# An LSTM recurrence: the first half's gates split over two PSUM banks, with two sets of banks

### What does this kernel compute?

```python
def step(carry, xp):                     # xp: x @ W_ih.T + b_ih + b_hh, 1024 numbers
    h, c = carry
    gates = xp + h @ W_hh.T
    i, f, g, o = jnp.split(gates, 4, axis=-1)
    c = sigmoid(f) * c + sigmoid(i) * tanh(g)
    h = sigmoid(o) * tanh(c)
    return ((h, c), h)
_, hs = jax.lax.scan(step, (h0, c0), jnp.swapaxes(x_proj, 0, 1))
logits = jnp.einsum('bth,lh->btl', lstm_out, W_lin) + b_lin
g = argmax(logits, axis=-1)[..., None]
w = g * lstm_out
inc = jnp.cumsum(w, axis=1)
return 2.0 * lstm_out + (inc - w) * fw_att + (inc[:, -1:, :] - inc) * bw_att
```

### Which lines change?

Half 0 gets two banks: gates i and f in one, g and o in the other. Its products signal `ma` after i and f, and a new semaphore `mc` after g and o; ScalarE waits for `ma` ahead of the sigmoid of i and f, and for `mc` ahead of the tanh of g. Half 1 keeps one bank and one signal. A set of gates is thus three banks, and there are two sets in place of three sets of two; `turn` works one step ahead in place of two, in the same place of TensorE's list, and only one turn stands ahead of the first step. The ring of three buffers for the stored projections stays.

```diff
-        psg = ps_("psg", [P, 3, 2, 512])
+        psg = ps_("psg", [P, 2, 3, 512])
+        sums_at = lambda n, x, g: psg[:, n % 2, 2 if x else g // 2, (g if x else g % 2) * C:(g if x else g % 2) * C + C]
+        block_of = lambda n, b, m: psg[:, n % 2, b].rearrange("p (g c) -> p g c", g=4)[:, 0:m]
...
-                        if n >= 3:
-                            pe.wait_ge(S["oa"], n - 2)
-                            pe.wait_ge(S["ob"], n - 2)
+                        if n >= 2:
+                            pe.wait_ge(S["oa"], n - 1)
+                            pe.wait_ge(S["ob"], n - 1)
                         for x in range(2):
                             for g in range(4):
-                                mm = pe.matmul(psg[:, n % 3, x, g * C:(g + 1) * C], xr[:, n % RING, 4 * x + g], k.ident[:],
-                                               start=(g == 0), stop=(g == 3), is_transpose=True, skip_group_check=True)
+                                mm = pe.matmul(sums_at(n, x, g), xr[:, n % RING, 4 * x + g], k.ident[:],
+                                               start=(g == 0 or (x == 0 and g == 2)),
+                                               stop=(g == 3 or (x == 0 and g == 1)), is_transpose=True, skip_group_check=True)
...
                         pe.wait_ge(S["h1"], h)
-                        part_of(0, 1, range(4)).then_inc(S["ma"], 1)
+                        part_of(0, 1, range(2)).then_inc(S["ma"], 1)
+                        part_of(0, 1, range(2, 4)).then_inc(S["mc"], 1)
                         part_of(1, 0, range(EARLY, 4))
                         part_of(1, 1, range(4)).then_inc(S["mb"], 1)
...
                     turn(0)
-                    turn(1)
...
-                            if n + 2 < total:
-                                turn(n + 2)
+                            if n + 1 < total:
+                                turn(n + 1)
...
                         act.wait_ge(S["ma"], n + 1)
-                        act.activation(gate[0][:, 1:3], both(0)[:, 0:2], ACT.Sigmoid).then_inc(S["fa"], 1)
-                        act.activation(gate[0][:, 3], both(0)[:, 2], ACT.Tanh).then_inc(S["ga"], 1)
-                        act.activation(gate[0][:, 4], both(0)[:, 3], ACT.Sigmoid).then_inc(S["oa"], 1)
+                        act.activation(gate[0][:, 1:3], block_of(n, 0, 2), ACT.Sigmoid).then_inc(S["fa"], 1)
+                        act.wait_ge(S["mc"], n + 1)
+                        act.activation(gate[0][:, 3], block_of(n, 1, 2)[:, 0], ACT.Tanh).then_inc(S["ga"], 1)
+                        act.activation(gate[0][:, 4], block_of(n, 1, 2)[:, 1], ACT.Sigmoid).then_inc(S["oa"], 1)
```

More of the change, by code:

```diff
@@ L1877, in stage_lstm @@
     WARM, RING = 4, 3
-    nm = ("z", "r0", "r1", "r2", "tt", "ma", "mb", "fa", "fb", "ga", "gb", "oa", "ob",
+    nm = ("z", "r0", "r1", "r2", "tt", "ma", "mc", "mb", "fa", "fb", "ga", "gb", "oa", "ob",
           "da", "db", "ca", "cb", "ta", "tb", "h0", "h1", "e", "sh", "q", "pe", "x3",
@@ L2095, in part_of @@
                             for g in blocks:
-                                mm = pe.matmul(psg[:, n % 3, x, g * C:(g + 1) * C], k.whhT[:, kk, 4 * x + g], k.hall[:, s, kk],
+                                mm = pe.matmul(sums_at(n, x, g), k.whhT[:, kk, 4 * x + g], k.hall[:, s, kk],
                                                start=False, stop=(kk == 1), skip_group_check=True)
@@ L2140, in _ @@
                     for n in range(total):
-                        both = lambda x: psg[:, n % 3, x].rearrange("p (g c) -> p g c", g=4)
                         act.wait_ge(S["ma"], n + 1)
-                        act.activation(gate[0][:, 1:3], both(0)[:, 0:2], ACT.Sigmoid).then_inc(S["fa"], 1)
-                        act.activation(gate[0][:, 3], both(0)[:, 2], ACT.Tanh).then_inc(S["ga"], 1)
-                        act.activation(gate[0][:, 4], both(0)[:, 3], ACT.Sigmoid).then_inc(S["oa"], 1)
+                        act.activation(gate[0][:, 1:3], block_of(n, 0, 2), ACT.Sigmoid).then_inc(S["fa"], 1)
+                        act.wait_ge(S["mc"], n + 1)
+                        act.activation(gate[0][:, 3], block_of(n, 1, 2)[:, 0], ACT.Tanh).then_inc(S["ga"], 1)
+                        act.activation(gate[0][:, 4], block_of(n, 1, 2)[:, 1], ACT.Sigmoid).then_inc(S["oa"], 1)
                         s = n - total + L if opening else -1
@@ L2151, in _ @@
                         act.wait_ge(S["mb"], n + 1)
-                        act.activation(gate[1][:, 1:3], both(1)[:, 0:2], ACT.Sigmoid).then_inc(S["fb"], 1)
-                        act.activation(gate[1][:, 3], both(1)[:, 2], ACT.Tanh).then_inc(S["gb"], 1)
-                        act.activation(gate[1][:, 4], both(1)[:, 3], ACT.Sigmoid).then_inc(S["ob"], 1)
+                        act.activation(gate[1][:, 1:3], block_of(n, 2, 4)[:, 0:2], ACT.Sigmoid).then_inc(S["fb"], 1)
+                        act.activation(gate[1][:, 3], block_of(n, 2, 4)[:, 2], ACT.Tanh).then_inc(S["gb"], 1)
+                        act.activation(gate[1][:, 4], block_of(n, 2, 4)[:, 3], ACT.Sigmoid).then_inc(S["ob"], 1)
                         act.wait_ge(S["cb"], n + 1)
```

### What does the profiler show before the change?

How to read it: one execution, slowest core, us unless ns; L and a number is a source line. 1 busy time by engine, 2 the same in 40 slices (tenths; PEclk the granted TensorE clock), 3 DMA queues, 4 the chain that set the end, 5 groups by cost and what they waited for, 6 DMA issues and landing times. The chain is left out here.

```text
span 4176.8 us, 61028 instructions
## 1 busy us (share of the span) xinstructions
PE 3518.3 (84%) x19585; PEld 2719.4 (65%) x19585; DVE 1860.8 (45%) x5745; ACT 871.1 (21%) x2377; POOL 1660.0 (40%) x1756
## 2 busy tenths in 40 slices
PE   6999999787888888869999366666778879999996
PEld 3444444477777778846666155555556559999996
DVE  4555400133445556643333722233445544444687
ACT  2333333200000011112222500000000004444453
POOL 2000000277777777731010577777777740000000
PEclk9999999878878888879999567888988999999998
DMA  4333444333444444532221643444455554433333
GB/s 145 150 146 149 145 180 168 141 111 113 119 121 133 135 127 141 153 111 68 62 81 56 204 134 110 120 130 141 145 153 163 167 160 151 141 108 116 107 107 108
DMA packets 224592, 544.84 MB, mean 130 GB/s; under 512 B 44195, under 2 KB 125350, under 8 KB 210447
## 3 DMA queue, kind: packets, MB, share of 16 engines
q1 hardware_dynamic: 139744, 314.86, 22.2%
q0 software_dynamic: 80768, 220.83, 18.7%
q10 hardware_dynamic: 3760, 5.24, 0.4%
HBM read 363.60 MB, written 176.74 MB: 129 GB/s over the span
## 5 line engine op out<-in xcount | busy, mean ns | idle before, releaser
L1671 POOL DMA_INDIRECT b_msg<-scratch_gtab,k_src_row x784 | 761.7, 972 | 257.2 <-issue 249.6
L909 POOL DMA_INDIRECT a_msg<-scratch_hrel,k_rel_row x784 | 759.3, 968 | 241.7 <-issue 233.1
L1720 PE MATMUL b_ps<-b_hit,b_msg 128*128 128x128 f32 x3136 | 484.0, 319 | 281.5 <-DMA b_msg<-scratch_gtab,k_src_row 271.6
L703 PE MATMUL r_psm<-k_w,r_xnT 128*128 128x512 f32 x1568 | 692.3, 596 | 5.1 <-ACT r_hst L667 4.2
L1720 PEld LDWEIGHTS b_ps<-b_hit,b_msg 128*128 128x128 f32 x3136 | 452.3, 229 | 353.7 <-issue 275.8
L975 PE MATMUL a_ps<-a_hit,a_msg 128*128 128x128 f32 x3136 | 508.6, 329 | 138.1 <-DMA a_msg<-scratch_hrel,k_rel_row 136.1
L975 PEld LDWEIGHTS a_ps<-a_hit,a_msg 128*128 128x128 f32 x3136 | 469.6, 237 | 169.3 <-issue 91.5
L2096 PE MATMUL l_psg<-k_hall,k_whhT 128*128 128x128 f32 x4672 | 567.1, 279 | 5.7 <-DVE k_hall L2213 5.4
L2096 PEld LDWEIGHTS l_psg<-k_hall,k_whhT 128*128 128x128 f32 x4672 | 544.4, 193 | 13.5 <-DVE k_hall L2213 5.9
L703 PEld LDWEIGHTS r_psm<-k_w,r_xnT 128*128 128x128 f32 x1568 | 292.8, 191 | 348.3 <-issue 340.1
L667 ACT COPY r_hst<-r_psm 128x512 f32<-128x512 f32 x392 | 229.3, 586 | 469.9 <-PE r_psm L703 469.2
(11 more groups left out here) (272 smaller groups left out, 3626.2 us busy)
## 6 DMA issues: line engine op xcount, KB each, us to landing
scratch_hrel<-r_hst SPq DMA_DIRECT2D x98, 1024.0 KB
l_xr<-scratch_xrow SPq DMA_DIRECT2D x146, 512.0 KB, 3.6
scratch_xrow<-n_xs SPq DMA_DIRECT2D x50, 512.0 KB, 3.1
a_msg<-scratch_hrel,k_rel_row POOLq DMA_INDIRECT x784, 2.8
b_msg<-scratch_gtab,k_src_row POOLq DMA_INDIRECT x784, 2.8
scratch_ybuf<-x_ys SPq DMA_DIRECT2D x7, 1024.0 KB, 13.4
scratch_xtab<-g_xn SPq DMA_DIRECT2D x49, 132.0 KB, 3.2
scratch_x<-n_xo SPq DMA_DIRECT2D x50, 128.0 KB, 3.6
```

The source lines that it names most:

```text
L703: mm = pe.matmul(psm[:, c % 4], xnT[:, u, kk], k.w[:, kk, c * 512:(c + 1) * 512], start=(kk == 0), stop=(kk == 1))
L909: pool.indirect_dma_start(msg[:, q, j], None, table, bass.IndirectOffsetOnAxis(ap=rows_of[:, g, j:j + 1].bitcast(U32), axis=0)).then_inc(s ...
L1671: pool.indirect_dma_start(msg[:, q, j], None, k.gtab, bass.IndirectOffsetOnAxis(ap=k.src_row[:, g, j:j + 1].bitcast(U32), axis=0)).then_in ...
L1720: mm = pe.matmul(ps[:, u, kk, 0:WIN], msg[:, g % SL, j, kk * P:(kk + 1) * P], hit[:, u, j], start=(j == 0), stop=(j == PER - 1))
```

### How long did it take before?

| | before |
|---|---|
| median of 3 runs | 4183.59 us (4181.93 to 4184.46) |
| the profiled execution: its time, its span | 4178.51 us, 4176.8 us |
| TensorE matmuls, weight loads | 3518.3 us (84%), 2719.4 us (65%) |
| VectorE, ScalarE, GpSimd | 1860.8 us (45%), 871.1 us (21%), 1660.0 us (40%) |
| recurrent matmuls, line 2096 | 4672 instructions, 567.1 us busy, idle 5.7 us before them |
| granted TensorE clock, mean of the span | 0.898 |
| granted TensorE clock, 3710.0 to 3714.8 us (in the recurrence) | 1.00 |

### What happened to the run time?

The edit hardly moved the run time (-0.3%).

The changed kernel takes 4171.33 us (median of 7 runs, 4165.45 to 4173.38), the kernel before 4183.59 us (7 runs, 4178.53 to 4184.74). The ratio is 0.997 (95% interval 0.9959 to 0.998): 12 us less, 0.3%.

The account below looks back on a forecast made before the run. The prediction took the chain of waits through h1 to bound the first two passes and TensorE's work the last; 96 steps of about 0.13 us, 12.5 us, off 4183.6 gave 4171 us, range 4165 to 4179.

Parts of the forecast that it names:

- TensorE is busy all the time, but 0.18 us of a step is waiting: First two passes: 40 TensorE instructions at 0.111 us need 4.44 us of a 4.62 us step; 0.18 us waits for h1.
- The first sigmoid gains 0.44 us, half 0 about 0.3, half 1 only 0.12 to 0.16: First two passes: sigmoid starts four instructions earlier; half 1's sums end 12 instructions behind half 0's, limiting h1's gain.
- The last pass gains nothing: Last pass: TensorE already runs without a wait, 44 instructions in 4.89 us, so its 50 steps gain nothing.
- Two sets in place of three and the turn one step ahead cost nothing: Turn in TensorE's list: same place, banks it overwrites were read a step ago, so no new wait expected.
- The feared wait: First recurrent matmul, adding to a bank just turned, might take 0.275 us, not 0.111; thought unlikely, eight transposes between; slower: 0.05.
- the price of 24 us for all 146 steps: Loss if every step's first recurrent matmul waited 0.275 us in place of 0.111: 24 us, kernel at 4207 us.
- 96 steps of 0.13 us, 12.5 us: Whole gain: 96 steps of the first two passes, about 0.13 us each, 12.5 us, giving 4171 us.

### Why was the prediction right?

The main cause: the first sigmoid of a step now starts as soon as the input and forget gates are summed, and that shortens the loop from state to state that set the step in the first two passes, from 4.62 to 4.49 us. With nothing but this early signal taken back, banks, sets and turn left as changed, the step was 4.62 us again and the kernel 0.9994 of the time before (0.9985 to 1.0003), where the whole change gave 0.997. Point by point:

- *TensorE is busy all the time, but 0.18 us of a step is waiting.* Right. At the pace of the last pass, 44 instructions in 4.89 us, the 40 of a step need 4.44 us of its 4.62. When one more product of half 1 was moved ahead of the wait for the state's second half, the step fell to 4.44 us and stayed there through both passes. Busy time tells less than half of it. A window of the kernel before that holds one such wait (us; busy us and instructions of TensorE's matmuls, its weight loads, VectorE, ScalarE, GpSimd; granted clock, DMA share, GB/s):

  ```profile
  3710.00:3714.80 4.80, 4.80 (x44) 4.72 (x44) 2.31 (x9) 1.95 (x8) 0.00 (x0) 1.00 0.38 110
  ```

  The matmuls were busy 4.80 of 4.80 us, the weight loads 4.72. The Trainium skill, Perfetto Trace Analysis, section "Identifying the Most-Contended Engine", warns that the busy share of matmuls is no good measure of how near TensorE is to its limit. With that warning this trace agrees: the matmuls show none of the 0.18 us. The same section of the Trainium skill names the weight loads' busy share as one of two measures to use instead. Here it shows 0.08 us of the 0.18; the instructions times the pace show all of it.
- *The first sigmoid gains 0.44 us, half 0 about 0.3, half 1 only 0.12 to 0.16.* Right. From the state's second half to the first sigmoid it took 1.25 us before and 0.81 after. The operation that makes half 0's state, counted from the moment when all four gates of half 0 are summed, started 0.30 us sooner (1.31 us behind it, in place of 1.61), half 1's 0.13 us. What held half 1 back are its own sums, 12 TensorE instructions behind those of half 0: in the changed kernel its sigmoid had 10.1 us of idle time before it in 146 steps, in the kernel before 1.1. When two TensorE instructions were moved behind the wait for the state, the step grew by twice 0.111 us, to 4.72 us; when two were moved ahead of it, it fell until TensorE's own work stopped it.
- *The last pass gains nothing.* Right: 4.89 us a step before and after, and in the three kernels made to test the change, even where the step of the first two passes was 4.72 us. There TensorE's list of 44 instructions is longer than the loop.
- *Two sets in place of three and the turn one step ahead cost nothing.* Right: with these and the split bank, but without the early signal, the kernel was as fast as before. The feared wait, that the first recurrent product stands still for a matmul's full 0.275 us because the turn has only just written its bank, isn't there either. In the changed kernel that product starts 0.88 us behind the first of the turn's eight transposes, eight times a pace of 0.11 us. Two smaller points were off. Seven transposes, not eight, stand between the one that writes a block and the first product added to it. And the price of 24 us for all 146 steps was too high: with 0.164 us more in a step, 40 instructions would have filled 4.60 us, still within the 4.62 of before, so that by this estimate only the last pass would have lost, 50 times 0.164 or 8 us.
- *96 steps of 0.13 us, 12.5 us.* The medians differ by 12.3 us, and the steps within the first two passes of the two traces by about as much (94 of 0.13). Two things not reckoned with stand beside it: the hand-overs between passes, each of which differs by up to 2.2 us between traces with the clock that TensorE is granted there, and the stages ahead of the recurrence, which began it anywhere from 3439.9 to 3447.7 us in the five traces. Against 21 later runs of the kernel before, with a median of 4182.17 us, the same kernel after would have gained 10.8 us. The sum is right for the right reason in its main term, but agreement to the last microsecond is luck.

### What carries over to other kernels?

Where an engine seems busy throughout, take its pace from a stretch where nothing else can bind and compare instructions times pace with the period: what is left over is waiting, and it bounds what a shorter chain can give, here 0.18 us of 4.62. When one link of a loop is shortened, look at once for the next thing that joins the loop further on; here the gain of 0.44 us at the first sigmoid was cut to 0.13 by the sums of the other half. Moving one product of that half ahead of the wait then gave another 0.05 us a step without a further bank, and moving one behind it cost 0.23, more than the split had gained. A wait can be made visible by moving a little of the work across it, with the total left the same.

### What did the runs show of the hardware?

Between two passes TensorE is idle some 2.8 to 3.0 us while VectorE shifts the states. Whether its clock then falls differs from hand-over to hand-over. Windows from the kernel after (us; busy us and instructions of TensorE's matmuls, its weight loads, VectorE, ScalarE, GpSimd; granted clock, DMA share, GB/s), then from the kernel with one more product ahead of the wait:

```profile
3653.00:3655.00 2.00, 0.00 (x0) 0.00 (x0) 1.51 (x8) 0.22 (x1) 0.00 (x0) 1.00 0.66 199
3655.00:3656.00 1.00, 0.97 (x5) 0.97 (x6) 0.11 (x1) 0.00 (x0) 0.00 (x0) 0.65 0.32 127
3656.00:3657.00 1.00, 1.00 (x7) 1.00 (x6) 0.00 (x0) 0.00 (x0) 0.00 (x0) 0.50 0.00 0
3657.00:3658.00 1.00, 1.00 (x7) 1.00 (x7) 0.00 (x0) 0.00 (x0) 0.00 (x0) 0.50 0.00 0
3658.00:3659.00 1.00, 1.00 (x8) 1.00 (x8) 0.00 (x0) 0.35 (x1) 0.00 (x0) 0.65 0.00 0
3659.00:3660.00 1.00, 1.00 (x12) 1.00 (x10) 0.76 (x3) 0.47 (x3) 0.00 (x0) 1.00 0.00 0
```

```profile
3645.60:3647.60 2.00, 0.00 (x0) 0.00 (x0) 1.53 (x8) 0.20 (x1) 0.00 (x0) 1.00 0.77 199
3647.60:3648.60 1.00, 0.99 (x8) 0.99 (x9) 0.09 (x1) 0.00 (x0) 0.00 (x0) 1.00 0.32 127
3648.60:3649.60 1.00, 1.00 (x11) 1.00 (x10) 0.00 (x0) 0.00 (x0) 0.00 (x0) 1.00 0.00 0
```

After nearly the same gap the first kernel goes on at a granted clock of 0.50 (1.2 GHz) with 7 instructions a microsecond, the other at 1.00 (2.4 GHz) with 11. The windows at 0.65 hold the change from one level to the other. The Trainium skill, TensorE: Matmul & The Clock Gate, section "What's actually happening", names the same two levels, 1.2 and 2.4 GHz. The trace agrees with them. From the last first sigmoid of a pass to the first of the next, a stretch that also holds the rest of the pass's last step, it took 8.3 to 9.5 us where the clock fell (both hand-overs of the kernel before, of the one after and of the one with the early signal taken back, and one of the kernel with a product moved behind the wait) and 7.3 to 7.4 us where it didn't (that kernel's other one, and both of the kernel with a product moved ahead of the wait). The gap itself doesn't tell them apart: the weight loads' idle time was 2.80 us in the one shown that fell and 2.84 in the one that didn't, and it was 2.87 both at the second hand-over of the kernel after, where the clock fell, and at the second of the kernel with a product moved behind the wait, where it didn't. What decides it stays open. Within one kernel, the one with a product moved behind the wait, the two hand-overs differ by 1.5 us; in a comparison that is about 12 us, such a difference can stand at each of the two without being the change's.
